# Sums of six visits instead of four in the narrow parts of a pairwise interaction kernel, with fifteen y buffers instead of thirteen

**Profiler page.** How to read it: one execution, slowest core, us unless ns; L and a number is a source line. 1 busy time by engine, 2 the same in 40 slices (tenths; PEclk the granted TensorE clock), 3 DMA queues, 4 the chain that set the end, 5 groups by cost and what they waited for, 6 DMA issues and landing times.

```text
span 633.4 us, 11900 instructions
## 1 busy us (share of the span) xinstructions
PE 613.3 (97%) x4876; PEld 323.1 (51%) x4876; DVE 457.8 (72%) x413; ACT 70.7 (11%) x156; POOL 446.7 (71%) x381
## 2 busy tenths in 40 slices
PE   3899999999999999999999999999999999999997
PEld 2567767677666767677633333333333333333443
DVE  3277778778777878887787787898998999980000
ACT  0211100101112010101111011010000101001111
POOL 6777777777777777777777776596997999980000
PEclk9799999999999999999999999999999999999999
DMA  8234444344333434433642442213131321400000
GB/s 257 61 111 111 111 129 113 109 132 118 103 111 109 132 106 119 129 112 110 168 112 75 114 103 80 83 49 88 53 87 45 93 63 42 153 2 7 1 1 0
DMA packets 33076, 58.66 MB, mean 93 GB/s; under 512 B 9784, under 2 KB 9920, under 8 KB 32896
## 3 DMA queue, kind: packets, MB, share of 16 engines
q1 hardware_dynamic: 19584, 42.94, 21.9%
q0 software_dynamic: 9984, 10.24, 7.6%
q10 hardware_dynamic: 3456, 4.72, 2.7%
HBM read 52.89 MB, written 0.00 MB: 84 GB/s over the span
## 4 chain that ended last, share of the span: by engine, by line
PE 90%; POOL 4%; DVE 2%; DMA 1%; issue 1%; ACT 0%; POOLq 0%; SPq 0%; DVEq 0%
PE prod L463 51%; PE zsum L487 24%; PE prod L507 5%; POOL y L410 4%; PE turned L441 4%; PE prod L526 2%; DVE y L665 2%; PE prod L470 2%; DMA y<-hot_tables 1%; PE turned L507 1%; PE zsum L507 1%; PE turned L426 1%; PE zsum L426 1%; PE turned L526 1%; POOLq L267 0%
## 5 line engine op out<-in xcount | busy, mean ns | idle before, releaser
L665 DVE TENSOR_TENSOR y<-prod,emb 128x1024 f32<-128x1024 f32 (+1 forms) x390 | 440.9, 1190 | 96.5 <-PE prod L463 96.0
L403 POOL DMA_INDIRECT raw<-tbl,idx x312 | 295.0, 945 | 98.3 <-issue 93.9
L463 PE MATMUL prod<-emb,kw 64*128 64x256 f32 (+1 forms) x2280 | 361.4, 460 | 0.2
L463 PEld LDWEIGHTS prod<-emb,kw 64*128 64x128 f32 x2280 | 212.0, 188 | 132.8 <-issue 76.3
L410 POOL TENSOR_TENSOR y<-y 128x1024 f32<-128x1024 f32 x65 | 151.5, 2368 | 21.8 <-DVE y L665 21.8
L487 PE MATMUL zsum<-y,cst 128*32 128x256 f32 (+1 forms) x2080 | 161.8, 437 | 2.0 <-DVE y L665 1.5
L487 PEld LDWEIGHTS zsum<-y,cst 128*32 128x32 f32 x2080 | 59.9, 109 | 90.4 <-DVE y L665 43.5
L590 ACT COPY diag<-turned 64x256 f32<-64x256 f32 (+1 forms) x59 | 25.9, 439 | 314.7 <-PE turned L441 296.6
L507 PE MATMUL prod<-z,raw 128*128 128x512 f32 x72 | 31.4, 595 | 0.0
L607 ACT COPY z<-zsum 128x256 f32<-128x256 f32 (+1 forms) x21 | 9.3, 444 | 192.5 <-PE zsum L487 192.5
L441 PEld LDWEIGHTS turned<-cst,raw 128*128 128x128 f32 x156 | 16.5, 142 | 26.7 <-issue 23.6
(11 more groups left out here) (27 smaller groups left out, 45.6 us busy)
## 6 DMA issues: line engine op xcount, KB each, us to landing
kw<-kstream SPq DMA_DIRECT2D x117, 320.0 KB
raw<-tbl,idx POOLq DMA_INDIRECT x312
emb<-emb ACTq DMA_DIRECT2D x72, 64.0 KB, 2.1
raw<-w SPq DMA_DIRECT2D x1, 1600.0 KB, 6.5
y<-hot_tables SPq DMA_DIRECT2D x2, 512.0 KB, 8.4
hot_idx<-hot_ids SPq DMA_DIRECT2D x1, 512.0 KB, 5.4
w_sb<-w SPq DMA_DIRECT2D x1, 512.0 KB
z_rest<-z SPq DMA_DIRECT2D x32, 8.0 KB
```

The costliest lines, as they stand in the source:

```text
L403: pool.indirect_dma_start(raw[:, slot, i, EMBED * f:EMBED * (f + 1)], None, tables[field], bass.IndirectOffsetOnAxis(ap=idx[:, t, field:fi ...
L463: last = pe.matmul(acc[:, f, to], w[rows, :], emb_of[rows, kept(h, n), cols], start=True, stop=True, tile_position=(EMBED * f, 0))
L665: dve.tensor_tensor(y[:, v % Y_RING, :, used].rearrange("p f (k c) -> p f k c", k=two), prod[v % PRODS][:, :, used].rearrange("p f (k c) - ...
```

**Old kernel.**

| | before |
|---|---|
| median of 3 runs | 633.39 us (633.31 to 635.19) |
| the profiled execution, its span | 635.19 us, span 633.4 us |
| PE busy | 613.3 us, 97% of the span |
| DVE busy | 457.8 us, 72% |
| GpSimd (POOL) busy | 446.7 us, 71% |
| ACT busy | 70.7 us, 11% |
| first narrow part, products and sums | about 23 to 173 us |
| second narrow part | about 174 to 319 us |
| wide part | about 320 to 568 us |
| chain that ended last | PE 90%, POOL 4%, DVE 2% |

**Task.**

```python
e = jnp.stack([tbl_f[ids[:, f]] for f in range(40)], axis=1)   # (1024, 40, 64)
p, q = e[:, row], e[:, col]                                    # 780 pairs of fields
z = jnp.einsum('bpk,epk,bpe->bp', p, kernel, q)                # (1024, 780)
h = jnp.concatenate([z, dense_ctx], axis=1)
h = jnp.maximum(h @ W_top1 + b_top1, 0.0)
h = jnp.maximum(h @ W_top2 + b_top2, 0.0)
y = h @ W_top3
```

**Modification.** The target size of a batch goes from 4 to 6 visits in the two narrow parts, its upper limit from 5 to 7, the sums of a narrow batch come due four visits after its last visit instead of three, and the ring of `y` has 15 places instead of 13.

```diff
-K_RING, RAW_RING, Y_RING, PRODS, DIAG_RING = 4, 12, 13, 3, 3
+K_RING, RAW_RING, Y_RING, PRODS, DIAG_RING = 4, 12, 15, 3, 3
...
-BATCHED = [4, 4, 4]
-
-MOST, CHANGE, UNEVEN = 5, 0.3, 0.06
+BATCHED = [6, 6, 4]
+
+MOST, CHANGE, UNEVEN = 7, 0.3, 0.06
 
 PARTS = [(0, 256), (256, 256), (512, 512)]
-LAG = [3, 3, 4]
+LAG = [4, 4, 4]
```

**Effect.** Change in run time: +0.49%.

| | before | after |
|---|---|---|
| median of 7 runs | 633.48 us (633.31 to 635.19) | 637.45 us (635.57 to 637.94) |
| ratio, 95% interval | | 1.0049 (1.0034 to 1.0064) |
| profiled execution, span | 633.4 us | 636.1 us |
| PE busy | 613.3 us | 613.1 us |
| batches of sums in each narrow part | 25 | 19 |

What follows compares the result with a forecast made beforehand. The prediction took TensorE to bound the narrow parts. Its terms, -4.6 (changes) +11 (waits for VectorE) -1.5 (lag) -1.5 (turns), were summed as +3.4 us; it forecast 636.6 us, range 632.5 to 639.5.

Steps and rivals of the forecast that it cites:

- Twelve changes fewer save 4.6 us: Narrow parts: cutting full groups 6+6+4 saves one cycle in each of twelve groups, 12 x 0.38 = 4.6 us.
- Runs of six add 10 to 12 us: Narrow parts: TensorE outpaces VectorE through three prod places, losing 0.42 to 0.5 us per run, 24 runs.
- 24 equal runs: Full groups of the narrow parts: two runs of six products each, 24 in all, each losing 0.42 to 0.5 us.
- the strongest way to the other side: Turns and lone visits break the runs, VectorE keeps up, stall mostly vanishes: about 629 us; faster by over 0.3%: 0.14.
- The longer lag removes some 1.5 us: Narrow parts: waits of sums for y, like one of 0.30 us, go away, some 1.5 us in all.
- Turns that break up the first part's runs spare another 1 to 2 us: First part: turns interrupt the long runs of products, sparing another 1 to 2 us.
- More places for y free nothing: Ring of y: more places bring no gain, as VectorE's idle time ends on products.

**Why the prediction was right, and which of its terms were off.**

The forecast was 636.6 us, range 632.5 to 639.5, slower by over 0.3% as the likeliest; measured were 637.45 us against 633.48, ratio 1.0049 (1.0034 to 1.0064).

**The main cause.** A batch is a group of visits whose results TensorE sums in one go; a change is its switch from products to sums and back. With batches of six the products come in runs of six, and `prod` still has three places. TensorE makes a visit in 0.855 us, VectorE begins one every 1.13, so the fifth and the sixth product wait for VectorE to finish the second and the third. A run of six takes 5.79 us from start to start instead of 5.35. VectorE then catches up during the sums and idles until the next run has made something. That this is the cause, and not dearer sums, late gathers or misplaced turns, was shown by leaving out half of VectorE's narrow work in both kernels: the run of six then took 5.38 us, and the kernel with the whole change was 4.56 us faster than the one without it (625.57 against 630.13), where with the full work it is slower.

The second narrow part, timed between the same two sums and brought to the same work:

| kernel | us |
|---|---|
| kernel before | 145.37 |
| the lag of four alone | 143.31 |
| batches of six alone | 150.23 |
| the whole change | 146.40 |
| whole change, thirteen places for y | 146.39 |
| half of VectorE's work, batches of four | 144.05 |
| half of VectorE's work, batches of six | 140.36 |

- **Twelve changes fewer save 4.6 us: right.** The planner cut each narrow part into 19 batches instead of 25. With half of VectorE's narrow work left out the saving measured 4.56 us. Of that 1.04 us is a wait for ScalarE that only the kernel with batches of four had, so 3.5 us is left between the medians, and 4.4 us between the profiled spans (629.7 and 624.2); twelve changes of 0.37 are 4.4. The Trainium skill, page "TensorEngine Tiling (Array Packing)", section "Key Properties", says that changing the tiling mode drains TensorE. The rows agree that a change costs time: products and sums use different tilings (ways of dividing TensorE's array), and each pair of changes cost about 0.37 us.
- **Runs of six add 10 to 12 us: the size was right, the count was not.** With the lag of four in both, going from batches of four to six cost 146.40 - 143.31 = 3.09 us in the second narrow part. With the 2.2 saved added back, the waits cost 5.3 us there, so an estimated 10.6 for two like parts. The whole kernels give 1.0049/0.9948 = 1.0102 of 635 us, that is 6.5, plus 3.5 to 4.4, or 10 to 11. But I had 24 equal runs. The trace has seven plain runs of six full visits in each part (7 x 0.44 = 3.1 us). The rest is in runs with lone visits (one step of 256 samples instead of two): in the second narrow part four of these last 0.6 to 1.1 us over their work and one change, where the worst with only the lag changed is 0.5 over. So lone visits did not ease the wait, as the strongest way to the other side had it, but made it worse. The pace of 1.144 us a visit was also a little off: it was 8.01 us over seven visits, with the tail of the last one in it; from start to start it is 1.13.
- **The longer lag removes some 1.5 us: mis-sized.** Alone it took the kernel from 634.96 to 631.50 us, ratio 0.9948 (0.9931 to 0.9965), about 3.3 us. The lag is how many visits behind its last one a batch is summed. At a lag of three the sums stand behind a product that waited only for the visit before their last, so they can find VectorE not done, and TensorE stops (0.30 and 0.43 us shown before). At a lag of four the product ahead has waited for that very visit, and no sum was shown waiting for VectorE. I had added up only these waits, 0.73 us in the second narrow part, where the lag gave 2.06 (145.37 to 143.31). At least part of the rest is where the sums cut the products: a run of 36 records took 4.38 us before, with a small product of another tiling in its middle, and 3.81 with the lag, which puts that product at its head. The shares were not measured apart. With batches of six the lag is worth still more, some 6 us (644.47 us without it, ratio 1.0144, against 1.0049 with it), so its worth depends on the batches.
- **Turns that break up the first part's runs spare another 1 to 2 us: not borne out.** It was never isolated, but both narrow parts kept the same seven plain runs of six. It stood beside the lag's term, and the two together, 3.0 us, came close to the 3.3 that the lag gives alone. That the forecast lay so near rests in part on this: two wrong terms made up for each other, which is luck. (The terms add up to +3.4 on 633.4, that is 636.8; the forecast said 636.6.) With batches of six at the lag of three, two turns in a row even cost 1.51 us of waiting for ScalarE.
- **More places for y free nothing: right.** With thirteen instead of fifteen the part above took 146.39 us against 146.40.

Summed with the measured terms: about -4 for changes, +10.5 for waits, -3.3 for the lag, +3.2 us; the ratio says +3.1. The sum is no check of its own, as the size of the waits was got in part from the same ratio. The change held one good part, the lag, and one that cost twice what that gave back: batches of six cost a net 6.5 us at a lag of four, and some 9 at a lag of three.

What stays open: batches of five, and a ring of four for `prod`. The latter does not fit. Three places of two banks, `zsum` and `turned` are eight banks in this kernel, and the Trainium skill, page "PSUM — Partial Sum Buffer", section "Specifications (TRN2)", gives eight as all there are; no run here shows that limit.

**What to carry to other kernels.**

A batch of one kind of work is a burst for the engine that reads it. Before grouping more of it to save changes, compare the burst with the ring between the two engines: with three places and a reader 1.3 times slower (1.13 against 0.855), four in a row ran free and six lost 0.44 us. A group of 16 visits had two such runs, 0.88 us, to save one change of 0.37. Mean shares of busy time (72% for VectorE here) do not show this. And test the parts of a joint change singly: the lag alone would have been a gain of 0.5%.

**What the runs showed of the hardware that was not expected.**

VectorE's reading of `prod` overlaps between neighbours when nothing is waited for: one instruction of 128x1024 lasts 1.22 us, but six without a gap take 6.88 us, and the next starts 1.13 us after the one before (134.31, 135.44), 0.09 before that one has ended. The product that waited for a place starts 0.05 us after it is read. In the half-work kernels 128x512 lasts 0.69 us, so 512 more columns cost 0.53 us, one column per 1.04 ns or so. The Trainium skill, page "VectorE: DVE Perf Modes", section "Why PSUM operands drop a tier", has float32 from PSUM at single rate, and section "The TRN2 errata — SBUF-src ops pay a fixed extra latency per instruction" gives VectorE 0.96 GHz; by that the 512 columns would be an estimated 0.533 us, and the rows agree.

At the start, the profiled execution before ran its first products at a mean granted clock of 0.91 (20 to 60 us) and never waited for a gather there; the one after had 0.96, came to the turns earlier, and waited 0.55 and 2.36 us for gathered rows:

```profile
25.84 0.41 PE L441 MATMUL turned<-cst,raw 128*128 128x128 f32 x2 [0.55 <-DMA raw<-tbl,idx]
...
36.59 0.41 PE L441 MATMUL turned<-cst,raw 128*128 128x128 f32 x2 [2.36 <-DMA raw<-tbl,idx]
```

The kernel with only the lag changed waited much the same there (2.4 us in all), as did every other kernel measured, the one before with half of VectorE's narrow work left out too (2.3 us), so this belongs to the start of an execution and not to the change.
